# A graph layer on one core: GpSimd's additions and copies taken out of the normalising stage

### What does this kernel compute?

```python
xn = _layernorm(x, axis=-1)
x = x + _L0_gnn_ref(xn, edge_index, batch0, ...) + _L0_mix_ref(xn[None], ...)[0]
x = x + _L0_ffn_ref(_layernorm(x, axis=-1)[None], ...)[0]

def _L0_mix_ref(inputs, Wq, bq, Wk, bk, Wv, bv, Wo, bo, bn_scale, bn_bias, bn_mean, bn_var):
    ...
    v = inputs @ Wv + bv
    ...
    out = v * jnp.sum(att, axis=1)[..., None]
    out = out @ Wo + bo
    out = (out - bn_mean) * jax.lax.rsqrt(bn_var + BN_EPS) * bn_scale + bn_bias
    return jax.nn.relu(out) + inputs
```

### What was edited?

In the normalising stage GpSimd keeps only the root. Mean and dot product are written straight to where they are kept (`xaggr`, `rowbias`). The scaled product is stored without the bias row; the row goes to memory by itself (`bv_dram`), is loaded to all partitions at the start of the second convolution, and VectorE adds it there to each mixing tile. The loaded rows have four buffers instead of two, and the moments of tile t + 2 come ahead of the normalisation of tile t + 1. The stage's loops are written out. In the preparation, the maxima over partitions are made by TensorE (a transpose, then a product with a block of ones) and VectorE (a maximum along the row, a diagonal, a copy).

```diff
-                pool.wait_ge(weights_max, 1)
-                pool.partition_all_reduce(sc[:, 0:8], wide[:], P, RMAX).then_inc(weights_all, 1)
...
+                pe.wait_ge(weights_max, 1)
+                pe.transpose(ps[0:8, 7, 0:P], wide[:], ident[:]).then_inc(weights_all, 1)
+                pe.wait_ge(weights_max, 2)
+                pe.matmul(ps[:, 7, P:P + 8], onesq[0:8], maxima[0:8], start=True, stop=True).then_inc(weights_all, 1)
...
+                link(dve.tensor_reduce(largest_of[0:8], ps[0:8, 7, 0:P], AX.X, ALU.max))
+                dve.tensor_scalar(maxima[0:8], ident[0:8, 0:8], largest_of[0:8], None, ALU.mult).then_inc(weights_max, 1)
+                dve.wait_ge(weights_all, 2)
+                link(dve.tensor_copy(sc[:, 0:8], ps[:, 7, P:P + 8]))
...
-                store_tiles(sp, norm_added, 0, lambda t, b: sp.dma_start(
-                    mix_dram[bass.ds(t, 1)].rearrange("t p n -> (t p) n"), ubuf[:, b]), norm_u, norm_ufree)
+                sp.dma_start(bv_dram, bvorow[0:1]).then_inc(norm_bv, 16)
+                for t in range(T):
+                    sp.wait_ge(norm_ubuf, t + 1)
+                    sp.dma_start(mix_dram[t], ubuf[:, t % 2]).then_inc(norm_u[t % 2], 16)
...
-                def keep(t, b):
-                    one = bass.ds(t, 1)
-                    pool.wait_ge(norm_bias, t + 1)
-                    pool.tensor_copy(xmean[:, one], aggr[:, b, 0:1])
-                    pool.tensor_copy(rowbias[:, one], xdot[:, b:b + 1]).then_inc(norm_kept, 1)
-
-                def add_bias(t, b):
-                    pool.wait_ge(norm_ubuf, t + 3)
-                    pool.tensor_tensor(ubuf[:, b], ubuf[:, b], bvorow, ALU.add).then_inc(norm_added, 1)
...
+                moments(0)
+                moments(1)
+                normalise(0)
+                for t in range(T):
+                    if t + 2 < T:
+                        moments(t + 2)
+                    if t + 1 < T:
+                        normalise(t + 1)
+                    low_parts(t)
...
+                for t in range(T):
+                    if t + XR < T:
+                        act.wait_ge(norm_xn, t + 1)
+                        act.dma_start(xin[t % XR], x_t[t + XR]).then_inc(norm_x[t % XR], 16)
+                    high_parts(t)
+                    if t >= 1:
+                        product(t - 1)
+                product(T - 1)
...
+                sp.dma_start(bvoall, bv_dram.to_broadcast([P, D])).then_inc(conv2_bv, 16)
                 load_counts(sp, conv2_c, conv2_low, conv2_agg)
...
+                    dve.tensor_tensor(mixbuf[:, b], mixbuf[:, b], bvoall, ALU.add).then_inc(conv2_mix, 1)
+                    dve.wait_ge(conv2_mix, t * 3 + 1)
                     dve.scalar_tensor_tensor(out=mixbuf[:, b], in0=mixbuf[:, b], scalar=mixs[:, one], in1=rows[:, MIXC],
                                              op0=ALU.mult, op1=ALU.add).then_inc(conv2_mix, 1)
```

More of the change, by code:

```diff
@@ L33 @@
 I32 = mybir.dt.int32
-RMAX = bass.bass_isa.ReduceOp.max
-RADD = bass.bass_isa.ReduceOp.add
 P = 128
@@ L97, in split_weight @@
     link(low_part(dve, parts, raw, scale))
[L100 to L114, removed]
 def store_counts(sp, dram, tile, stored):
@@ L137, in gps_layer_kernel @@
     deg_dram = nc.dram_tensor("deg_dram", [PW, QW, WIN], F32).ap()
+    bv_dram = nc.dram_tensor("bv_dram", [1, D], F32).ap()
     mix_dram = nc.dram_tensor("mix_dram", [T, P, D], F32).ap()
@@ L170, in gps_layer_kernel @@
         dinv = sb("dinv", [P, T])
-        xmean = sb("xmean", [P, T])
+        xaggr = sb("xaggr", [P, T, 2])
         xrstd = sb("xrstd", [P, T])
@@ L191, in gps_layer_kernel @@
         veps = sb("veps", [P, 2])
-        xdot = sb("xdot", [P, 2])
         mx = sb("mx", [P, 2, 8])
@@ L239, in gps_layer_kernel @@
         assert NB % 2 == 0 and QW * PW == NWIN
-        xin = z32(3072, 2 * D).rearrange("p (b n) -> p b n", b=2)
-        norm_x = [sem(f"norm_x_loaded{b}") for b in range(2)]
+        XR = 4
+        xin = [z32(at, D) for at in (3072, 3072 + D, 3072 + 4 * NE, 3072 + 4 * NE + D)]
+        norm_x = [sem(f"norm_x_loaded{b}") for b in range(XR)]
         oneblock = z32(5632, P)
@@ L255, in gps_layer_kernel @@
         onesq = regionB[:, 11264:11264 + P]
-        onerow = regionB[0:1, 11392:11392 + P]
+        largest_of = regionB[:, 11392:11393]
+        maxima = regionB[:, 11393:11401]
         BO, MEAN, SCALE, BIAS = range(4)
@@ L323, in _ @@
                 sp.wait_ge(prep_turned, NJ)
-                for b in range(2):
-                    sp.dma_start(xin[:, b], x_t[b]).then_inc(norm_x[b], 16)
+                for b in range(XR):
+                    sp.dma_start(xin[b], x_t[b]).then_inc(norm_x[b], 16)
             @block.gpsimd
@@ L577, in gps_layer_kernel @@
         norm_u = [sem(f"norm_mix_stored{b}") for b in range(2)]
-        norm_ufree = sem("norm_mix_buffers_free")
         norm_moments = sem("norm_moments")
@@ L582, in gps_layer_kernel @@
         norm_xn = sem("norm_xn_ready")
-        norm_bias = sem("norm_row_bias_done")
+        norm_bias = sem("norm_row_biases_done")
         norm_turned = sem("norm_xn_transposed")
@@ L588, in gps_layer_kernel @@
         norm_ubuf = sem("norm_mix_tile_scaled")
-        norm_added = sem("norm_mix_tile_ready")
-        norm_kept = sem("norm_mean_and_row_bias_kept")
+        norm_bv = sem("norm_bias_of_mix_stored")
         with nc.Block() as block:
@@ L594, in _ @@
             def _(sp):
-                store_tiles(sp, norm_added, 0, lambda t, b: sp.dma_start(
-                    mix_dram[bass.ds(t, 1)].rearrange("t p n -> (t p) n"), ubuf[:, b]), norm_u, norm_ufree)
+                sp.dma_start(bv_dram, bvorow[0:1]).then_inc(norm_bv, 16)
+                for t in range(T):
+                    sp.wait_ge(norm_ubuf, t + 1)
+                    sp.dma_start(mix_dram[t], ubuf[:, t % 2]).then_inc(norm_u[t % 2], 16)
+                for b in range(2):
+                    sp.wait_ge(norm_u[b], 16 * T // 2)
@@ L598, in _ @@
+                sp.wait_ge(norm_bv, 16)
             @block.gpsimd
             def _(pool):
-                def root(t, b):
+                for t in range(T):
                     pool.wait_ge(norm_var, t + 1)
-                    pool.tensor_tensor(xrstd[:, bass.ds(t, 1)], veps[:, b:b + 1], half[:, 0:1], ALU.pow
+                    pool.tensor_tensor(xrstd[:, t:t + 1], veps[:, t % 2:t % 2 + 1], half[:, 0:1], ALU.pow
                                        ).then_inc(norm_rstd, 1)
-                def keep(t, b):
-                    one = bass.ds(t, 1)
-                    pool.wait_ge(norm_bias, t + 1)
-                    pool.tensor_copy(xmean[:, one], aggr[:, b, 0:1])
-                    pool.tensor_copy(rowbias[:, one], xdot[:, b:b + 1]).then_inc(norm_kept, 1)
@@ L611, in add_bias @@
-                def add_bias(t, b):
-                    pool.wait_ge(norm_ubuf, t + 3)
-                    pool.tensor_tensor(ubuf[:, b], ubuf[:, b], bvorow, ALU.add).then_inc(norm_added, 1)
[L615 to L629, removed]
             @block.vector
             def _(dve):
[L633 to L639, removed]
+                def moments(t):
+                    b = t % 2
+                    dve.wait_ge(norm_x[t % XR], t // XR * 16 + 16)
+                    dve.bn_stats(stats[:, b], xin[t % XR]).then_inc(norm_moments, 1)
+                    dve.wait_ge(norm_moments, t * 2 + 1)
+                    dve.bn_aggr(xaggr[:, t], stats[:, b]).then_inc(norm_moments, 1)
@@ L640, in norm, with normalise @@
                     dve.wait_ge(norm_moments, t * 2 + 2)
-                    dve.tensor_scalar(veps[:, b:b + 1], aggr[:, b, 1:2], EPS, None, ALU.add).then_inc(norm_var, 1)
-                def normalise(t, b):
+                    dve.tensor_scalar(veps[:, b:b + 1], xaggr[:, t, 1:2], EPS, None, ALU.add).then_inc(norm_var, 1)
+                def normalise(t):
+                    b = t % 2
                     dve.wait_ge(norm_rstd, t + 1)
-                    dve.wait_ge(norm_turned, t + 1)
-                    dve.tensor_scalar(xn[:, b], xin[:, b], aggr[:, b, 0:1], xrstd[:, bass.ds(t, 1)],
+                    if t >= 2:
+                        dve.wait_ge(norm_turned, t - 1)
+                    dve.tensor_scalar(xn[:, b], xin[t % XR], xaggr[:, t, 0:1], xrstd[:, t:t + 1],
@@ L651, in normalise, with low_parts @@
                     dve.tensor_tensor_reduce(out=junk, in0=xn[:, b], in1=wqbkrow, scale=1.0, scalar=0.0,
-                                             op0=ALU.mult, op1=ALU.add, accum_out=xdot[:, b:b + 1]).then_inc(norm_bias, 1)
-                def low_parts(t, b):
+                                             op0=ALU.mult, op1=ALU.add, accum_out=rowbias[:, t:t + 1]
+                                             ).then_inc(norm_bias, 1)
+                    dve.wait_ge(norm_bias, t + 1)
+                def low_parts(t):
                     dve.wait_ge(norm_xh, t + 1)
-                    at = bass.ds(t * P, P)
```

(54 more changed lines are left out.)

### What does the profiler show before the change?

One profiled execution on the slowest core, in us unless ns is written; L12 is line 12 of the kernel. 1 busy time (PEld: TensorE's weight loads), 2 busy tenths in 40 slices (PEclk: granted clock), 3 DMA queues, 4 the chain that ended last, 5 costly groups with the idle time before them and its releaser, 6 DMA issues. The chain is left out here.

```text
span 2002.5 us, 35770 instructions
## 1 busy us (share of the span) xinstructions
PE 1855.8 (93%) x11575; PEld 946.6 (47%) x11580; DVE 1346.3 (67%) x3620; ACT 820.2 (41%) x2166; POOL 632.5 (32%) x817
## 2 busy tenths in 40 slices
PE   7577799999999999997899999999998999999954
PEld 4333465555555655554344444444443444444422
DVE  5799689999999999998224333333332666666687
ACT  2322488888888888886220111111110000000046
POOL 3055455555555555562000000000000222222224
PEclk9699899999999999998999999999998999999989
DMA  7044111111111111111111211111211333333379
GB/s 242 25 128 129 35 41 49 52 41 41 41 41 42 41 57 45 41 41 40 40 43 61 77 59 59 59 59 63 75 59 61 114 117 120 116 114 116 117 204 122
DMA packets 57000, 151.41 MB, mean 76 GB/s; under 512 B 15808, under 2 KB 15936, under 8 KB 56880
## 3 DMA queue, kind: packets, MB, share of 16 engines
q1 hardware_dynamic: 39136, 116.96, 16.5%
q10 hardware_dynamic: 12672, 23.07, 3.8%
q0 software_dynamic: 5072, 9.87, 3.4%
HBM read 96.78 MB, written 53.10 MB: 75 GB/s over the span
## 5 line engine op out<-in xcount | busy, mean ns | idle before, releaser
L844 PE MATMUL ps<-regionA,regionZ 128*128 128x512 f16 (+1 forms) x2880 | 608.5, 361 | 2.4 <-DVE regionZ L1045 2.1
L969 POOL TENSOR_SCALAR regionB<-col,regionB 128x128 f16<-128x128 f16 x480 | 364.2, 770 | 261.8 <-PE ps L855 258.6
L844 PEld LDWEIGHTS ps<-regionA,regionZ 128*128 128x128 f16 x2880 | 257.6, 98 | 251.2 <-issue 1.7
L1404 PE MATMUL ps<-regionA,regionZ 128*128 128x512 f16 x1710 | 375.4, 380 | 0.0
L1404 PE MATMUL ps<-regionB,regionZ 128*128 128x512 f16 x1710 | 375.2, 380 | 0.0
L1404 PEld LDWEIGHTS ps<-regionA,regionZ 128*128 128x128 f16 x1710 | 167.5, 98 | 203.2 <-issue 2.2
L1404 PEld LDWEIGHTS ps<-regionB,regionZ 128*128 128x128 f16 x1710 | 167.6, 98 | 199.7 <-issue 1.9
L1024 DVE TENSOR_SCALAR regionB<-col,regionB 128x128 f16<-128x128 f16 x960 | 223.2, 273 | 0.0
L926 ACT CAST regionB<-ps 128x240 f16<-128x240 f32 x480 | 170.9, 356 | 103.0 <-PE ps L855 99.4
L1489 DVE SCALAR_TENSOR_TENSOR regionZ<-ps,f_z,rows 128x512 f32<-128x512 f32 x30 | 22.5, 751 | 280.1 <-PE ps L1405 280.1
L1021 DVE TENSOR_TENSOR regionB<-col,regionB 128x240 f16<-128x240 f16 x480 | 201.6, 420 | 0.3 <-issue 0.3
(11 more groups left out here) (245 smaller groups left out, 2042.2 us busy)
## 6 DMA issues: line engine op xcount, KB each, us to landing
regionZ<-counts_dram SPq DMA_DIRECT2D x60, 960.0 KB, 4.7
counts_dram<-regionB SPq DMA_DIRECT2D x30, 928.0 KB, 3.7
regionZ<-in_x ACTq DMA_DIRECT2D x58, 256.0 KB, 2.7
mix_dram<-regionZ SPq DMA_DIRECT2D x30, 256.0 KB, 2.0
regionZ<-mix_dram ACTq DMA_DIRECT2D x30, 256.0 KB, 2.9
out<-regionB SPq DMA_DIRECT2D x30, 256.0 KB, 3.1
out<-regionZ POOLq DMA_DIRECT2D x30, 256.0 KB, 4.9
regionA<-in_W SPq DMA_DIRECT2D x3, 1024.0 KB, 14.2
```

The costliest lines, as they stand in the source:

```text
L844: ins = pe.matmul(ps[:, 2 + g % SB, 0:n], gparts[:, b, l, k, :], xparts[:, r, k, a:a + n], start=(k == 0 and l == 0 and r == 0), stop=(k = ...
L969: ins = pool.tensor_scalar(lowhot[:, u % RING, q], col16[:, 0:P], column(low, t, u, q), None, ALU.is_equal)
L1404: pe.matmul(ps[:, b, :], cbuf[:, b, i, :], y[:, i, h, :], start=False, stop=False)
```

### How long did it take before?

| what | before |
|---|---|
| time, median of 3 runs (lowest to highest) | 2003.94 us (2001.76 to 2004.1) |
| the profiled execution, its own time | 2004.21 us |
| its span | 2002.5 us |
| busy in the span: TensorE | 1855.8 us, 93% |
| VectorE | 1346.3 us, 67% |
| ScalarE | 820.2 us, 41% |
| GpSimd | 632.5 us, 32% |
| from 120 to 140 us: TensorE, VectorE, GpSimd busy | 15.73, 18.17, 10.60 us |
| granted TensorE clock there, and from 71 to 94 us | 1.00, 0.50 |

### What happened to the run time?

The kernel now needs 1.8% less time.

The changed kernel takes 1967.47 us (median of 4 runs, 1965.95 to 1968.6), the kernel before 2003.01 us on the same chip: a ratio of 0.9822, 95% interval 0.9805 to 0.9839. That is 35.5 us, or 1.8%, faster, where 1979 us (1970 to 1988) had been forecast: the way was right, the size too small. The profiled execution took 1967.11 us, its span is 1965.2 us, 37.3 us under the span of before. TensorE is busy 1851.9 us in it (94%), VectorE 1343.1 us (68%), GpSimd 584.8 us (30%).

The account below looks back on a forecast made before the run. VectorE was taken to bound the normalising stage, then TensorE at 3.3 us per tile. Steady tiles -20, head -5.5 + 2.5, tail -3, bias row load +1: -25 us, about 1979 us, 1970 to 1988 in 8 cases of 10.

Parts of the forecast that it names:

- VectorE sets the pace and GpSimd's addition holds it up: Normalising stage: VectorE bounds the 4.10 us per tile; its normalisation takes 1.37 us beside GpSimd's addition, 0.55 us without, 0.82 us hindrance.
- the floor of 3.24 us for TensorE: Normalising stage: TensorE's 3.24 us per tile, transposes through products, binds after the change; 3.3 us per tile allowed, 20 us saved.
- VectorE's round falls to about 3.2 us: Normalising stage: VectorE's time per tile loses 0.82 us of hindrance and about 0.1 us of waiting, to about 3.2 us.
- The head of the stage: Start of the normalising stage: about 5.5 us back without GpSimd's reduction, about 2.5 us paid for the TensorE detour.
- The tail: End of the normalising stage: products no longer pass through GpSimd's additions to their stores; 3 us saved, an allowance.
- The second convolution: VectorE's added addition, about 0.69 us per tile, fits in its 2.1 us wait for TensorE; loading the bias row may cost 1 us.

### Why was the prediction right in its way and too small in its size?

**The main cause.** Most of the gain is the time per tile in the normalising stage, 4.06 us before and 3.03 us after: 27.0 of the 37.3 us by which the profiled span shrank. Before, GpSimd's addition of the bias row started 0.17 us ahead of VectorE's normalisation in each round of the steady stage and held it up, so that 0.55 us of work took 1.37 us on the engine that set the pace. With that addition alone moved away, and order, buffers, copies and reduction left as they were, the normalisation took 0.55 us, the time per tile fell to 3.55 us, and the kernel took 1984.87 us (ratio 0.9908); that is 13.4 of the 27.0 us. With the rest of the change to the stage VectorE's round falls below TensorE's, and TensorE sets the pace at 3.03 us. This rest is the new order, four row buffers instead of two, no copies on GpSimd and written-out loops; how much each of them gives, no run separates.

**That VectorE sets the pace and GpSimd's addition holds it up** was right, by that run. What the forecast did not see is that the addition need not go: put back on GpSimd behind the root of a tile four later, in the new order and with three buffers for the products, it left the normalisation at 0.55 us, the time per tile at 3.03 us and the kernel at 1969.14 us (ratio 0.9823, against 0.9822 without it). It cost 20 us where it stood; where it follows a normalisation that has already begun, what shows of it is 1.35 us in the pause before the score stage. The collision goes by who begins: the addition that began first kept its 1.26 us, and the normalisation ended 0.28 us after it; in the changed kernel the normalisation begins 0.15 us ahead of the root and keeps its 0.55 us, and the root takes 0.80 us instead of 0.55. The Trainium skill, "SBUF — State Buffer", section "Who interferes with whom", says that an instruction like this normalisation can use a pair of ports that it shares with GpSimd, and that "Issue order, not op shape, decides who blocks". The traces agree on the order, with 1.37 and 0.55 us for the normalisation; that the port is what they collide on, no run here shows.

**The step that failed is the floor of 3.24 us for TensorE, with 0.06 us of allowance on top: 3.3 us per tile and 20 us saved.** The 3.24 us ran from the start of a tile's transposes to the recorded end of its last product. When the next transposes are ready they start before that recorded end: after, they follow 3.02 us apart, with the same 0.60 to 0.66 and 2.75 us in the records. 26 tiles at 3.03 instead of 3.3 us are 7.0 us, of the 12.3 us by which the span shrank more than the 25 us forecast. The trace of the kernel before hinted at a lower floor, but did not show 3.03 us: transposes at 97.21 us start before the recorded end of the products ahead of them (92.65 + 4.73 = 97.38), and near the end of the stage two tiles' transposes follow 3.18 us apart (203.29 and 206.47) without a wait on TensorE in the rows. The Trainium skill, "TensorE: Matmul & The Clock Gate", section "Step-by-step: what each phase is for", says that the drain of one product overlaps the filling of the next, so that a stream costs less for each than one alone. The trace agrees that the next work starts before the recorded end of a group, by 0.16 us here; the ends of products are modelled in the profile, so no run shows that this is the drain.

**That VectorE's round falls to about 3.2 us** was near for the old order (3.27 us in the round without a wait for rows, with the addition alone moved) and too high for the new one: normalisations follow 2.94 us apart (107.54 - 104.60), in part because the root is ready when the normalisation begins, where VectorE waited 0.17 us for it in the old order. VectorE got below TensorE's 3.03 us, which a round of 3.27 us would not have done. The four row buffers may count too, though no run has them alone: with two, and the addition alone moved, VectorE waited about 0.5 us for a row in every second tile; in the changed kernel that wait is gone.

**The head of the stage**, forecast at 3 us (5.5 us back without GpSimd's reduction, 2.5 us paid for the maxima by TensorE and VectorE in its place), gave 3.76 us at the first normalisation: the wait of 6.51 us for the root is gone, and the detour by TensorE ends the weight splits 1.95 us later (81.13 against 79.18 us). That the dead time hangs on GpSimd's reduction is shown: with the reduction put back the first normalisation started at 87.48 us again (83.70 us without it), and the score stage 4.74 us later. What it costs is not told by its bracket, though: of the 16.45 us of idleness only the part after the root's input was ready counts, 86.83 - 80.94 = 5.89 us before, 86.86 - 80.92 = 5.94 us with the reduction put back, 0.09 us without it. Whether GpSimd is held for all of the 16.4 us or only from the input's arrival on stays open, as both lengths came out alike wherever the reduction stood (16.37 to 16.45 us, 5.83 to 5.94 us). The Trainium skill, "GPSIMD Engine Reference", section "2.1 Instruction dispatch", gives about 6 us, without an instruction in the profile, for the first call of newly loaded code. The 5.9 us agree in size, if they are the whole of it; that loading is what passes here, no row shows.

**From the first normalisation to the third tile** the forecast had nothing, and 1.86 us came. After, the granted TensorE clock stands at 0.50 (1.2 GHz) until 90 us and at 1.00 (2.4 GHz) from 92 us; before, at 0.50 until 96 us and at 1.00 from 98 us. The slow clock lasts about as many tiles, but the rounds between them are shorter: the first two tiles' transposes start 2.33 us apart instead of 3.07, and the first tile's products take 4.31 us instead of 4.73.

**The tail**, allowed 3 us without a row, gave 4.3 us (1.80 in the last two tiles, 2.52 to the next stage). The rows of it were there to be read: ScalarE waited 4.22 and 2.48 us for stores that waited for GpSimd. With the addition alone moved the tail was as short as with the whole change (a pause of 3.71 us against 3.74 and, before, 6.26), so it hung on the additions.

**The second convolution** came out as forecast: the addition, 683 ns, was paid from the wait for TensorE, which fell from 2.1 to 1.3 us per tile, and from the start of the scores to the last aggregation the kernel takes 0.6 us more (1 us forecast). From there to the end the profiled execution took 87.7 us instead of 88.7, 1.0 us that no run ties to the change: three kernels with parts of it took 88.7 to 88.9 us.

### What carries over to other kernels?

When a VectorE instruction is twice as long in one place as in another, look at what GpSimd has begun just before it; letting the VectorE instruction begin first can be worth as much as taking the work off GpSimd. Take an engine's floor from the distance between two starts where it did not wait, not from the recorded end of a group. Work moved to another stage costs little as long as it fits into a wait there, which is read from the idle time before the instruction that ends the wait.

### What did the runs show of the hardware that was not expected?

The reduction over partitions on GpSimd shows 0.40 us in the profile, but the root that follows it starts 5.9 us after its input is ready, in the kernel before and with the reduction put back alike, and 0.09 us after it when there is no reduction. And a normalisation that met an addition in progress did not wait for all of it and then take its own 0.55 us: it ended 0.28 us after the addition's recorded end when it began 0.17 us behind it, and 0.27 us after it (171.87 against 171.60) when, in the kernel with the addition back behind the root, it began 0.40 us before that end.
